# A recurrent mixer with a gated feed-forward, one core: the step-size product in 16-bit halves, a third step-size buffer, the last sums on VectorE

## The edit

- `dt_product`: `wd` now holds 16-bit halves of W_dt times 256, and `tsb` 16-bit halves of ts. Its high half lies in rows 0 to 63, its low half in rows 64 to 127; the high half of the weight stands in both. One matmul with 128 rows makes (high + low of ts) x high weight, a second with 64 rows adds high ts x low weight, both into the same bank.
- For this, `rms` writes the scaled ts twice (`tsd`, 128 columns a token tile), `turn_sm` makes four transposes for ts and four for B into another bank, `turn_ts` makes two copies instead of one, and DVE makes the low half (`ts_low`, 64x512). The weight comes by two DMAs instead of one, through the third `mx` buffer; ACT casts it at u = 15 (128x2048), DVE takes the low half at u = 16 (64x2048).
- The factor 256 is taken out by scales in relu, exp and the sums, which cost no instruction.
- `mx` has three buffers instead of two; `ub` has three instead of four.
- In the tail, the four sums are made by DVE (`dt_sum(g)`, behind `negative` of tiles 6, 10 and 14 and at the end) instead of POOL.
- ACT makes `root(0)` ahead of the first two `weight_high`.
- Some semaphores are merged; the waits are the same in sense.

```diff
-            tsb = sb(st, "tsb", [R + N, 2, T])
-            wd = sb(st, "wd", [P, DT * P])
+            tsb = sb(st, "tsb", [P, 2, T], F16)
+            btb = sb(st, "btb", [N, 2, T])
+            wd = sb(st, "wd", [P, 2, DT * P], F16)
+            bdw = sb(st, "bdw", [P, DT])
+            tsd = sb(st, "tsd", [P, TPC, 2 * R])
...
-            mx = sb(st, "mx", [P, 2, J, T])
+            mx = sb(st, "mx", [P, 3, J, T])
...
-                            sp.dma_start(wd[0:R, :].rearrange("p (w d) -> p w d", d=P), wdt[0:DT].rearrange("w r d -> r w d")
-                                         ).then_inc(f_const, 16)
+                            for half in range(2):
+                                sp.dma_start(wdr[half * R:half * R + R, :].rearrange("p (w d) -> p w d", d=P),
+                                             wdt[0:DT].rearrange("w r d -> r w d")).then_inc(f_const, 16)
...
+                        act.activation(tsb[:, c % 2, :], misc[0][:, :], ACT.Copy).then_inc(f_ts, 1)
+                        act.wait_ge(f_tt, LEAD + 2 * c + 2)
...
+                        act.activation(btb[:, c % 2, :], misc[1][0:N, :], ACT.Copy).then_inc(f_ts, 1)
...
+                    root(0)
                     for w in range(2):
                         weight_high(w)
-                    root(0)
...
+                        if u == 15:
+                            act.wait_ge(f_const, LEAD + 144)
+                            act.wait_ge(f_bl, LEAD + 1)
+                            act.activation(wd[:, 0, :], wdr, ACT.Copy, scale=WS).then_inc(f_ap, 1)
...
-                        if u >= 4:
-                            v.wait_ge(f_us[u % 4], LEAD + 16 * (u // 4))
-                            v.wait_ge(f_wx, LEAD + u - 3)
-                        v.scalar_tensor_tensor(ub[:, u % 4, :], main[u % 3][:, :], 1.0, xc[:, u % 2, :],
+                        if u >= 3:
+                            v.wait_ge(f_us[u % 3], LEAD + 16 * (u // 3))
+                            v.wait_ge(f_wx, LEAD + u - 2)
+                        v.scalar_tensor_tensor(ub[:, u % 3, :], main[u % 3][:, :], 1.0, xc[:, u % 2, :],
...
+                    def ts_low(c):
+                        v.wait_ge(f_ts, LEAD + 2 * c + 1)
+                        v.tensor_tensor(tsb[R:2 * R, c % 2, :], misc[0][R:2 * R, :], tsb[R:2 * R, c % 2, :], ALU.subtract
+                                        ).then_inc(f_tl, 1)
...
+                        if u == DT:
+                            v.wait_ge(f_ap, LEAD + 7)
+                            v.scalar_tensor_tensor(wd[0:R, 1, :], wdr[0:R, :], WS, wd[0:R, 0, :], ALU.mult, ALU.subtract
+                                                   ).then_inc(f_bl, 1)
...
                         if w == 12:
                             low_low(5)
+                        if w in (6, 10, 14):
+                            dt_sum((w - 6) // 4)
                     low_low(6)
+                    dt_sum(G - 1)
...
-                    for g in range(G):
-                        dt_sum(C - 1, g)
...
-                            pe.wait_ge(f_ts, LEAD + c + 1)
+                            pe.wait_ge(f_tl, LEAD + c + 1)
                             if c == 0:
-                                pe.wait_ge(f_const, LEAD + 128)
+                                pe.wait_ge(f_bl, LEAD + 4)
                         misc_free(pe, m)
-                        pe.matmul(misc[m % 2][:, :], wd[0:R, w * P:(w + 1) * P], tsb[0:R, c % 2, :], start=True, stop=True
-                                  ).then_inc(f_pre, 1)
+                        pe.matmul(misc[m % 2][:, :], wd[:, 0, w * P:(w + 1) * P], tsb[:, c % 2, :], start=True, stop=False)
+                        pe.matmul(misc[m % 2][:, :], wd[0:R, 1, w * P:(w + 1) * P], tsb[0:R, c % 2, :], start=False,
+                                  stop=True).then_inc(f_pre, 1)
```

More of the change, by code:

```diff
@@ L134, in mixer_kernel @@
             xc = sb(st, "xc", [P, 2, T])
-            ub = sb(st, "ub", [P, 4, T])
+            ub = sb(st, "ub", [P, 3, T])
             halo = sb(st, "halo", [P, 2, DT, 2 * K - 2])
@@ L169, in mixer_kernel @@
             groups = ((0, R), (R, N), (R + N, N))
[L171 to L178, removed]
+            (f_const, f_nv, f_sd, f_xn, f_tp, f_xh, f_xl, f_sc, f_hi, f_lo, f_z, f_mm, f_cv, f_e, f_u, f_wx,
+             f_hl, f_hs, f_sm, f_rv, f_rq, f_rm, f_tt, f_ts, f_tl, f_bt, f_pre, f_mx, f_nab, f_ex, f_ln, f_dt, f_a, f_b, f_ap,
+             f_bl, f_bs, f_du, f_ru, f_dv) = (sem("f_" + a) for a in (
+                "const nv sd xn tp xh xl sc hi lo z mm cv e u wx hl hs sm rv rq rm tt ts tl bt pre mx nab ex ln dt a b ap "
+                "bl bs du ru dv").split())
+            f_x, f_w = ([sem(f"f_{a}{b}") for b in range(2)] for a in ("x", "w"))
+            f_ww, f_ws, f_ds = ([sem(f"f_{a}{b}") for b in range(3)] for a in ("ww", "ws", "ds"))
+            f_us = [sem(f"f_us{b}") for b in range(3)]
             def least(eng, s_, count):
@@ L257, in load_du @@
                             sp.wait_ge(f_xn, LEAD + TT)
-                            for b in range(2):
-                                sp.wait_ge(f_ds[b], LEAD + 16 * G // 2)
-                            for b in range(4):
-                                sp.wait_ge(f_us[b], LEAD + 16 * DT // 4)
+                            for b in range(3):
+                                sp.wait_ge(f_ds[b], LEAD + 16 * (2, 1, 1)[b])
+                            for b in range(3):
+                                sp.wait_ge(f_us[b], LEAD + 16 * len(range(b, DT, 3)))
                         else:
@@ L324, in _ @@
                         store_dt(C - 1, g)
-                    for b in range(2):
-                        sp.wait_ge(f_ds[b], LEAD + 16 * G * C // 2)
-                    for b in range(4):
-                        sp.wait_ge(f_us[b], LEAD + 16 * LAST // 4)
+                    for b in range(3):
+                        sp.wait_ge(f_ds[b], LEAD + 16 * (6, 5, 5)[b])
+                    for b in range(3):
+                        sp.wait_ge(f_us[b], LEAD + 16 * len(range(b, LAST, 3)))
                     sp.wait_ge(f_bt, LEAD + 16 * C)
@@ L530, in rms @@
                         v.wait_ge(f_rv, LEAD + 8 * c + 8)
-                        for g, (o, n) in enumerate(groups):
-                            dst = cT[:, c * TPC:(c + 1) * TPC, :] if g == 2 else sm[:, :, o:o + n]
+                        for g, dst in ((0, tsd[:, :, 0:R]), (0, tsd[:, :, R:2 * R]), (1, sm[:, :, R:R + N]),
+                                       (2, cT[:, c * TPC:(c + 1) * TPC, :])):
+                            o, n = groups[g]
                             v.tensor_tensor(dst, sm[:, :, o:o + n],
@@ L584, in _ @@
                             ssm_out(c - 1)
+                        if 1 <= c < C and q == 4:
+                            ts_low(c - 1)
                         if c < C - 1:
@@ L623, in _ @@
                     rms(C - 1)
+                    ts_low(C - 1)
                     low_low(4)
```

118 lines of the change are left out of this document (68 added, 50 removed).

## What the kernel has to compute

```python
proj = hidden_states @ W_in.T                       # 2048 x 4096, the first half is x
x, gate = (proj[..., :D_IN], proj[..., D_IN:])
# causal convolution over 4 taps, then
x = jax.nn.silu(xc)
ssm = x @ W_x.T                                     # 64 + 16 + 16 columns
ts, Bm, Cm = (ssm[..., :R], ssm[..., R:R + N], ssm[..., R + N:])
ts = rms_forward(ts); Bm = rms_forward(Bm); Cm = rms_forward(Cm)
dt = jax.nn.softplus(ts @ W_dt.T + b_dt)            # the step sizes, 2048 x 2048, R = 64
# then a scan over the tokens with exp(dt * A) as decay
```

## Where the time went without the edit

| | |
|---|---|
| Median of 3 runs | 2848.04 us (2847.8 to 2849.38) |
| Profiled execution, its time | 2847.95 us |
| Its span in the trace | 2846.1 us |
| Mean granted clock of TensorE | 0.985 of full speed |
| Busy, whole span | PE 96%, DVE 84%, POOL 71%, ACT 56% |

### Its profile

The page is one execution under the profiler, slowest core; times in us unless marked ns, Lnnn a source line. Parts: engine busy times, 40 slices in busy tenths (PEclk is TensorE's granted clock), DMA queues, the critical chain, the costliest instruction groups (busy, mean ns, idle before and its releaser), DMA issues.

```text
span 2846.1 us, 42471 instructions
## 1 busy us (share of the span) xinstructions
PE 2729.3 (96%) x15428; PEld 1573.9 (55%) x15428; DVE 2382.7 (84%) x2899; ACT 1584.9 (56%) x2639; POOL 2006.7 (71%) x950
## 2 busy tenths in 40 slices
PE   6999999879999999999999999988999999999999
PEld 3555555345555555555555555556666666556544
DVE  6987765479999998888888888897999999999910
ACT  4454544556666666767777767664555555545400
POOL 2311232278899998889898979796888888899711
PEclk9999999889999999999999999999999999999999
DMA  7745474264555645444545444654554546866441
GB/s 234 244 143 184 127 269 163 81 187 152 182 182 151 189 129 155 131 150 129 155 131 165 128 147 124 191 179 132 135 149 126 159 110 165 261 165 188 139 125 56
DMA packets 337759, 449.25 MB, mean 158 GB/s; under 512 B 170608, under 2 KB 180080, under 8 KB 333136
## 3 DMA queue, kind: packets, MB, share of 16 engines
q1 hardware_dynamic: 337552, 446.54, 52.0%
HBM read 312.56 MB, written 133.91 MB: 157 GB/s over the span
## 4 chain that ended last, share of the span: by engine, by line
PE 47%; DVE 18%; issue 7%; DMA 3%; POOL 2%; ACT 1%; SPq 1%; DVEq 0%; POOLq 0%; ACTq 0%
PE bank L1628 10%; DVE inj L1362 9%; PE turned L1558 9%; PE bank L1600 9%; PE bank L1602 9%; DVE ysum L1380 6%; PE bank L1676 6%; PE back L1642 2%; DMA h_s<-work 1%; DVE work L1416 1%; PE bank L1611 1%; POOL inj L1500 1%; DMA work<-in_wout 1%; PE back L1569 1%; DMA gs_s<-work 1%
## 5 line engine op out<-in xcount | busy, mean ns | idle before, releaser
L1500 POOL TENSOR_TENSOR inj<-dub,bb 128x2048 f32<-128x2048 f32 x256 | 1160.8, 4535 | 257.7 <-PE turned L1558 241.0
L1362 DVE TENSOR_TENSOR_SCAN inj<-decay,carry,inj 128x512 f32<-128x512 f32 x1024 | 1283.8, 1269 | 32.3 <-POOL inj L1500 17.7
L1215 ACT ACTIVATE decay<-dtb,aneg 128x512 f32<-128x512 f32 x1024 | 704.7, 688 | 698.7 <-DVE inj L1362 693.0
L1558 PE MATMUL turned<-ident,inj 128*128 128x128 f32 x4096 | 627.2, 276 | 38.6 <-DVE inj L1362 25.9
L1558 PEld LDWEIGHTS turned<-ident,inj 128*128 128x128 f32 x4096 | 503.4, 142 | 252.2 <-DVE inj L1362 78.9
L1380 DVE SCALAR_TENSOR_TENSOR ysum<-turned,cT,ysum 128x512 f32<-128x512 f32 x721 | 527.9, 732 | 115.4 <-PE turned L1558 114.1
L1600 PE MATMUL bank<-xx,work 128*128 128x512 f16 x1408 | 534.5, 380 | 0.9 <-ACT work L1228 0.9
L1602 PE MATMUL bank<-xx,work 128*128 128x512 f16 x1408 | 534.4, 380 | 0.0
L1581 PE MATMUL bank<-xx,work 128*128 128x512 f16 x1536 | 374.9, 381 | 23.2 <-POOL work L1478 23.2
L702 PE MATMUL main<-xx,ww 128*128 128x512 f16 x1536 | 343.9, 381 | 1.5 <-DVE xx L483 1.5
L1515 POOL TENSOR_TENSOR ysum<-ysum,work 128x512 f32<-128x512 f32 x239 | 305.0, 1276 | 10.5 <-ACT work L1253 10.5
(11 more groups left out here) (134 smaller groups left out, 2963.6 us busy)
## 6 DMA issues: line engine op xcount, KB each, us to landing
bb<-bt_s SPq DMA_DIRECT2D x128, 512.0 KB, 5.7
ww<-w_s SPq DMA_DIRECT2D x48, 512.0 KB, 3.9
work<-in_gu_q SPq DMA_DIRECT2D x88, 256.0 KB, 3.4
h_s<-work SPq DMA_DIRECT2D x88, 256.0 KB, 4.0
u_s<-ub SPq DMA_DIRECT2D x64, 256.0 KB, 4.5
dt_s<-mx SPq DMA_DIRECT2D x16, 1024.0 KB, 5.6
dtb<-dt_s SPq DMA_DIRECT2D x32, 512.0 KB, 8.7
gs_s<-work SPq DMA_DIRECT2D x64, 256.0 KB, 5.9
```

What stands on the lines that cost most here:

```text
L1215: act.activation(decay[j % 2][:, :], dtb[:, step % 2, j, :], ACT.Exp, scale=aneg[:, step % G * J + j, n:n + 1]).then_inc(s_dec, 1)
L1362: v.tensor_tensor_scan(inj[:, s % RING, j, :], decay[j % 2][:, :], inj[:, s % RING, j, :], carry[:, step % G * J + j, n:n + 1], ALU.mult, ...
L1500: pool.tensor_tensor(inj[:, e % RING, :, :], dub[:, step % 2, :, :], bb[:, e % 8:e % 8 + 1, :].broadcast_to([P, J, T]), ALU.mult).then_inc ...
L1558: mm = pe.transpose(turned[t % 2][:, j * P:(j + 1) * P], inj[:, s % RING, j, t * P:(t + 1) * P], ident[:, :])
```

## Expected

PE was taken to bound the chunks, with room on DVE. The terms, 29.7 - 1.3 + 1.6 - 0.8 + 11.9 = 41.1 us off 2847.95, gave 2806.9, say 2807 us; range 2801 to 2820.

## Measured

Faster: a run takes 1.1% less time than it did.

| | before | after |
|---|---|---|
| Median | 2848.44 us (2847.8 to 2849.38, 4 runs) | 2816.4 us (2814.51 to 2820.5, 4 runs) |
| Ratio to before, 95% interval | | 0.9888 (0.9874 to 0.9903) |
| Profiled execution, time and span | 2847.95, 2846.1 us | 2815.07, 2813.3 us |
| Mean granted clock of TensorE | 0.985 | 0.988 |

The changed kernel is faster, by 32.0 us in the medians and 32.8 us between the profiled spans. The forecast was 41.1 us (2807, with 2801 to 2820 as the range), so the median lies inside the range and 9.4 us above the forecast. Between the profiled spans the sum fell short by 8.3 us.

What follows compares the result with a forecast made beforehand.

Steps and rivals of the forecast that it cites:

- The product: Chunks: a step-size product on PE falls from 1.14 to 0.43 us, gaining 9.9 us a chunk, 29.7 for three.
- The bound of 0.75: Chunks: upper bound in us for one step-size product, if its two matmuls don't overlap; would take 15 of 29.7 us away.
- the DVE case: Rival in the chunks: DVE becomes the bound and a third to a half of the gain is lost; 2819 us, chance 0.11.
- The transposes: Chunks: four more transposes on PE per chunk, some 0.44 us each chunk, 1.3 us lost over three.
- The start: Before the first unit: x scaled sooner, PE starts at 19.1 to 19.2 instead of 20.79; 1.6 us gained, bounds 0 and 2.
- The weight load: Chunk 0: doubled load delays ACT, then DVE by 4.9 us; PE feels it at `turn_sm`; 0.8 us lost, bounds 0 and 5.
- The ring `ub`: Chunks: with three buffers DVE waits for the store of three units before; costed at nothing, cover thin in chunk 0.
- The tail: After the chunks: DVE sets the pace at 1.39 us a tile, no store wait; 11.9 us gained, bounds 7 and 13.
- The clock in the tail: Rival: PE's clock halves early in the tail, so the end comes 4 to 5 us later; 2811.5 us, chance 0.20.
- DVE as the bound: Rival in the chunks: DVE has more work than PE's 7 us in places; 2819 us, chance 0.11.
- The dearer product: Rival in the chunks: weight loads or switches show in the new product, costing 8 us; 2815 us, chance 0.07.
- The ring: Rival: units wait for `ub` stores; a loss if delay plus landing exceeds 22.7 us at every unit; 2875 at 24, chance 0.03.

Runs made afterwards that it cites:

- experiment 1: The changed kernel with the second matmul of each step-size product given 128 rows instead of 64; 2810.66 us, ratio to before 0.9855.
- experiment 6: The changed kernel with the tail's four sums back on GpSimd (factor 1/256 left out) and a wait as with two `mx` buffers; 2819.39 us.

## Review

### Why the prediction was right in the main, and where it fell short

**What bounds the kernel.** Right: PE bounds the chunks. It stays busy for 111.54 of 111.54 us, and DVE still waits for its units, 7.8 us in chunk 1. That this is the forecast figure is chance: PE's stretch shrank by 6.4 us and not by 9.5, and DVE has a wait of 2.7 us that the sum left out, `ts_low` for ACT's copy to `tsb`. With the product as cheap as forecast (experiment 1) only 2.6 us are left.

**The product.** This is the term that was mis-sized, and it holds the whole shortfall: 9.4 us in the chunks, where the sum missed by 8.3. It took the matmuls at 0.216 us each from a unit, "the units, which switch from fp32 to 16 bit in the same way, show no such gap". But the units have 128 rows, as `w_x` has, and the product's second matmul has 64. What differs is the number of rows, not the precision: 0.31 to 0.32 us a matmul, 0.62 to 0.635 a product, and back to 0.43 with 128 rows in both (experiment 1), with 108.9 us a chunk against the forecast 108.4. The bound of 0.75 did hold it. That the median stands inside the range, then, is owed to the range's width: its upper end came from the DVE case, which didn't occur. The sign was there in the trace of before, in rows that the prediction does not use, the weight loads around a product (128 rows, 64, 128):

```profile
438.00 0.29 PEld L732 LDWEIGHTS misc<-tsb,wd 64*128 64x128 f32 x2
439.06 0.98 PEld L702 LDWEIGHTS main<-xx,ww 128*128 128x128 f16 x6 [0.76 <-issue]
```

The unit's matmuls start at 439.06, and so does their load. Behind low-rank matmuls, which have 128 rows as well, the load runs ahead (at 492.20, for a unit that starts at 492.41).

**The transposes**, 0.44 us a chunk: nothing contradicts it. 117.89 - 16.8 + 16 x 0.635 + 0.44 = 111.7, measured 111.54.

**The start.** Right in mechanism and size: 1.85 us between the profiles, PE's first transpose at 18.92 behind the tables, and 1.6 us when the move is undone.

**The weight load.** The place was wrong, and the size came out at 1.4 us for 0.8 here and at up to 3.3 in the other profiles, inside the bounds of 0 and 5. I followed the wait along ACT and DVE to `turn_sm`; DVE's lag was made up. The doubled load's other cost was in the DMA queues: the weights of unit 18 were late by 1.28 us.

**The ring `ub`.** Right: among DVE's waits of the front stage none is for a store of u. A ring of four beside the other edits wasn't run.

**The tail.** 12.4 us for 11.9, and DVE's pace (1.38 to 1.39 us a tile), the absent store wait and the end came as worked out. PE took 1.31 us a tile and not 1.08, by the same mis-sized product, which DVE's pace just hid. And the sum said nothing on which part brings the gain. The sums on DVE, half as long as on GpSimd, cost 1.3 us; the product, whose gain I had priced in the chunks only, brings 9.2 here. On the price of the addition itself the trace agrees with the Trainium skill (GPSIMD Engine Reference, Performance versus the Vector engine): 2.28 us against 4.50. It was the wrong quantity to compare, since the one engine was the pacing one and the other idle.

**The rivals.** *The clock in the tail* came only for a moment: the granted clock falls for some 3.5 us, around tiles 9 and 10, and returns. The window of it:

```profile
508.00:512.00 4.00, 4.00 (x11) 1.15 (x10) 3.88 (x7) 3.95 (x4) 0.00 (x0) 0.57 0.32 131
```

DVE's tiles stay 1.38 us apart but for one of 1.48, so it costs next to nothing. PE had waited 2.10 us for DVE's `negative` before it. *DVE as the bound* did not come, though in experiment 1 PE waits for it, 0.5 us a chunk. *The dearer product* came, "weight loads or switches show", with 9.4 us where I had put 8; I gave it 0.07, and the measured 2816.4 stands near its 2815. *The ring* did not come. *The second program* changed by 0.9 us between the two profiles; over the experiments, none of which edits it, it took 2278.3 to 2282.9 us. Where that spread comes from stays open, and since one run of each kernel was profiled, so does how much of the difference between runs of one kernel (2814.51 to 2820.5 us) lies there.

### What to carry to other kernels

Before you cost a new matmul by its neighbours' pace, compare the number of rows as well as type and columns, and read the weight-load row beside the matmul row: a load that starts with its own matmul is one that isn't hidden. A short matmul can be filled to its neighbours' height for nothing, if the rows are there. And work that is moved from a slow idle engine to a fast busy one is to be priced in the stream it joins, not by its own length; the idle engine's price is the time for which it holds a buffer that the busy one needs.

### What the runs showed that I had not expected

- A change between 128 and 64 rows in neighbouring 16-bit matmuls of 512 columns costs 0.1 us each way: 0.31 to 0.32 us from start to start instead of 0.216; 64 rows behind 64 rows take 0.22.
- A tile of the old tail, one fp32 product of 64 rows and three 16-bit matmuls, took PE 1.83 us at the full clock and 3.45 at half, against 1.39 on DVE: much of the tail's gain was the end of that.
- After a stall of 7.04 us with the new product (experiment 6) the granted clock was back at 1.00 some 8 us later (from 520 on). Before, after a stall of 5.22 us, it stayed at half until about 558 (0.51 over 534 to 554, 0.50 over 554 to 558, 1.00 from 559 on); PE ran fp32 products among 16-bit matmuls there until 553, and 16-bit matmuls alone behind them. That the products are the reason isn't shown.
